# Moving the pieces of neighbouring chunks to other units of a chunk, in a selective-scan block followed by an expert layer

**Trace summary.** One profiled execution on the slowest core, in us unless ns is written; L12 is line 12 of the kernel. 1 busy time (PEld: TensorE's weight loads), 2 busy tenths in 40 slices (PEclk: granted clock), 3 DMA queues, 4 the chain that ended last, 5 costly groups with the idle time before them and its releaser, 6 DMA issues. The chain is left out here.

```text
span 5125.6 us, 73809 instructions
## 1 busy us (share of the span) xinstructions
PE 4743.5 (93%) x25011; PEld 3928.1 (77%) x25011; DVE 3896.7 (76%) x3682; ACT 3578.0 (70%) x7283; POOL 3394.4 (66%) x3845
## 2 busy tenths in 40 slices
PE   7899999999999999999999999998699999999999
PEld 5777777777777777777777777777588888888887
DVE  4999999999999999999999999999732222222221
ACT  7888888988888898888889888988422222222222
POOL 6999999999999999999999999999410000000000
PEclk8999999999999999999999999999799999999999
DMA  2111111111112111111211111111220101010110
GB/s 95 50 55 56 62 60 55 56 57 56 54 59 65 54 54 59 55 56 58 62 55 56 54 59 55 56 63 50 85 74 25 50 25 50 25 50 25 40 35 17
DMA packets 139310, 272.50 MB, mean 53 GB/s; under 512 B 12561, under 2 KB 46225, under 8 KB 138546
## 3 DMA queue, kind: packets, MB, share of 16 engines
q1 hardware_dynamic: 138936, 267.77, 16.3%
HBM read 216.86 MB, written 50.86 MB: 52 GB/s over the span
## 5 line engine op out<-in xcount | busy, mean ns | idle before, releaser
L361 POOL TENSOR_TENSOR dbh<-du,b_rep 128x1020 f32<-128x1020 f32 x1024 | 2415.2, 2359 | 63.0 <-PE h_tok L548 54.2
L1238 DVE TENSOR_TENSOR_SCAN dbh<-da,dbh 128x1024 f32<-128x1024 f32 x1024 | 2319.3, 2277 | 15.2 <-POOL dbh L364 7.8
L967 ACT ACTIVATE da<-delta,neg_a 128x255 f32<-128x255 f32 x4096 | 1702.8, 468 | 264.3 <-DVE dbh L1238 261.1
L548 PE MATMUL h_tok<-ident,dbh 128*128 128x128 f32 x8192 | 1170.7, 283 | 298.3 <-DVE y_t L1249 275.1
L548 PEld LDWEIGHTS h_tok<-ident,dbh 128*128 128x128 f32 x8192 | 941.9, 144 | 570.6 <-DVE dbh L1238 401.0
L1249 DVE SCALAR_TENSOR_TENSOR y_t<-h_tok,c_tok,y_t 128x512 f32<-128x512 f32 x1664 | 1151.7, 733 | 31.2 <-PE h_tok L548 31.1
L511 PE MATMUL ring<-xn,w_big 128*128 128x256 f32 x4096 | 1031.6, 396 | 8.1 <-ACT xn L869 4.4
L1598 DVE SCALAR_TENSOR_TENSOR g_lo<-g,wf,g_hi 128x512 fp32r<-128x512 f32 x256 | 194.3, 759 | 1068.4 <-ACT g_hi L1559 1068.4
L1555 ACT ACTIVATE g<-h_ps,early 128x512 f32<-128x512 f32 x256 | 176.3, 688 | 1014.4 <-PE h_ps L1503 1014.4
L511 PEld LDWEIGHTS ring<-xn,w_big 128*128 128x128 f32 x4096 | 785.0, 200 | 125.1 <-ACT delta L951 16.0
L325 POOL TENSOR_TENSOR cv<-cv,taps 128x512 f32<-128x512 f32 x384 | 491.3, 1280 | 51.1 <-ACT taps L897 38.9
(11 more groups left out here) (124 smaller groups left out, 5177.4 us busy)
## 6 DMA issues: line engine op xcount, KB each, us to landing
b_rep<-b_scr SPq DMA_DIRECT2D x512, 256.0 KB, 3.2
x_t<-in_x SPq DMA_DIRECT2D x32, 512.0 KB, 4.6
x<-in_x SPq DMA_DIRECT2D x32, 512.0 KB, 4.6
x_scr<-x SPq DMA_DIRECT2D x32, 512.0 KB, 4.2
tn_scr<-d SPq DMA_DIRECT2D x32, 512.0 KB, 4.3
tn<-tn_scr SPq DMA_DIRECT2D x32, 512.0 KB, 6.7
x2t<-x_scr SPq DMA_DIRECT2D x32, 512.0 KB, 5.4
out<-x2t SPq DMA_DIRECT2D x16, 1024.0 KB, 5.1
```

The source lines that it names most:

```text
L361: pool.tensor_tensor(slot[:, :, 1:T], du[:, half, :, 1:T], rep, ALU.mult)
L548: mm = pe.transpose(h_tok[:, ts, d * P:d * P + P], dbh[:, unit % HS, d, ts * P:ts * P + P], ident[:, :])
L967: last = act.activation(da[:, unit % DS, d, 1:T], delta[:, k % 2, HT * half + d, 1:T], ACT.Exp, scale=neg_a[:, HT * half + d, n:n + 1])
L1238: dve.tensor_tensor_scan(h, da[:, unit % DS].rearrange("p a t -> p (a t)"), h, 0.0, ALU.mult, ALU.add).then_inc(h_ready, 1)
```

**Old kernel.**

| what | value |
|---|---|
| time, median of 3 runs (lowest to highest) | 5122.34 us (5118.88 to 5123.94) |
| profiled execution: its own time, its span | 5127.43 us, 5125.6 us |
| granted TensorE clock, mean | 0.972 |
| 500 to 616 us: TensorE, VectorE, ScalarE, GpSimd busy, of 116 us | 106.55, 115.80, 102.58, 109.25 us |
| 1500 to 1616 us: the same | 105.99, 115.77, 103.90, 106.56 us |
| 1000 to 2200 us: wait of VectorE's scans for GpSimd | 2.3 us, 11 times |
| start of `centre1` in two chunks that follow each other | 1037.37 and 1150.58 us |

**Reference program.**

```python
# x: 2 images of 512 channels x 4096 tokens; 1024 inner channels, 16 states, 4 taps
xn = layer_norm(channel_norm(x)) * ln_w + ln_b
xin, z = split(xn @ in_proj_w.T)                  # 1024 + 1024
xs = silu(causal_conv(xin, conv_w) + conv_b)      # 4 taps along the tokens
dt, Bm, Cm = split(xs @ x_proj_w.T)               # 32, 16, 16
delta = softplus(dt @ dt_proj_w.T + dt_proj_b)
h = exp(delta_t * A) * h + (delta_t * u_t) * B_t  # for each token, channel and state
y = sum_over_states(h * C_t) + u * D_skip
x = x + (y * silu(z)) @ out_proj_w.T
t = tokens(x)
x = x + experts(layer_norm(t))                    # router, W1, gelu, W2
```

**Modification.** All calls stay; many are issued at another unit, on GpSimd, TensorE and ScalarE, and one on VectorE. In `RING` TURN_C changes places with TB0. The same is done in the first chunk, which is written out apart. The main moves of the loop, each from and to a unit of the same engine's program:

```diff
-        (MEAN1, 2), (Z23, 1), (X_PROJ, 1), (MEAN2, -1), (DT0, 1), (DT1, 1), (TB0, 0), (TURN_C, 1), (TB1, 0),
+        (MEAN1, 2), (Z23, 1), (X_PROJ, 1), (MEAN2, -1), (DT0, 1), (DT1, 1), (TURN_C, 1), (TB0, 0), (TB1, 0),
...
 GpSimd
-   unit 1: first_decay(k, 1)
+   unit 2: first_decay(k, 1)
-   unit 2: make_du(k, 1)
+   unit 4: make_du(k, 1)
-   unit 4: make_carry(k, 1)
+   unit 8: make_carry(k, 1)
-   unit 8: add_tap(k + 1, 0, 0), add_tap(k + 1, 0, 1)
-   unit 10: add_tap(k + 1, 0, 2)
+   unit 7: add_tap(k + 1, 0, 0)
+   unit 9: add_tap(k + 1, 0, 1)
+   unit 11: add_tap(k + 1, 0, 2)
-   unit 12: sum_tokens(k - 2)
+   unit 15: sum_tokens(k - 2)
-   unit 13, 14, 15: add_tap(k + 1, 1, 0), add_tap(k + 1, 1, 1), add_tap(k + 1, 1, 2)
+   unit 12, 14, 14: add_tap(k + 1, 1, 0), add_tap(k + 1, 1, 1), add_tap(k + 1, 1, 2)
-   unit 16, 17, 18: add_tap(k + 1, 2, 0), add_tap(k + 1, 2, 1), add_tap(k + 1, 2, 2)
+   unit 16, 16, 17: add_tap(k + 1, 2, 0), add_tap(k + 1, 2, 1), add_tap(k + 1, 2, 2)
-   unit 24: keep_tail(k + 2)
+   unit 6: keep_tail(k + 1)
-   unit 29: make_du(k + 1, 0), make_carry(k + 1, 0)
+   unit 26: make_du(k + 1, 0)
+   unit 30: make_carry(k + 1, 0)
...
 TensorE
-   unit 3: in_tile(k + 1, 1, 0), in_tile(k + 1, 1, 1)
-   unit 4: turn_back(k - 1, 3), in_tile(k + 1, 2, 0), in_tile(k + 1, 2, 1), in_tile(k + 1, 3, 0)
-   unit 7: out_tile(k - 1, 0, 3), out_tile(k - 1, 1, 0), out_tile(k - 1, 1, 1), in_tile(k + 1, 3, 1)
+   unit 2: in_tile(k + 1, 0, 0), in_tile(k + 1, 0, 1), in_tile(k + 1, 1, 0)
+   unit 3: in_tile(k + 1, 1, 1)
+   unit 4: turn_back(k - 1, 3), in_tile(k + 1, 2, 0)
+   unit 5: in_tile(k + 1, 2, 1), out_tile(k - 1, 0, 0)
+   unit 6: in_tile(k + 1, 3, 0), out_tile(k - 1, 0, 1), in_tile(k + 1, 3, 1), out_tile(k - 1, 0, 2)
...
-   unit 20: x_proj(k + 1, 0), in_tile(k + 1, 11, 1)
-   unit 21: x_proj(k + 1, 1)
-   unit 22: token_mean(k - 1, MEAN2, x2)
-   unit 23: dt_pair(k + 1, 0), dt_pair(k + 1, 1), turn_back(k, 0), turn_c(k + 1)
+   unit 20: x_proj(k + 1, 0), in_tile(k + 1, 11, 0)
+   unit 21: in_tile(k + 1, 11, 1), x_proj(k + 1, 1)
+   unit 22: token_mean(k - 1, MEAN2, x2), dt_pair(k + 1, 0), dt_pair(k + 1, 1)
+   unit 23: turn_c(k + 1)
+   unit 24: turn_back(k, 0)
    unit 25: turn_back(k, 1)
    unit 26 to 31: (not changed)
...
 ScalarE
+   unit 0: square2(k - 2)
    unit 0: first_y(k - 1, 1, 2)
    unit 1: take_z(k, 3)
-   unit 2: rstd2(k - 2)
+   unit 1: rstd2(k - 2)
    unit 2: first_y(k, 0, 0)
    unit 3: affine(k + 1)
-   unit 4: first_exps(k, 1)
+   unit 5: first_exps(k, 1)
-   unit 5: take_xin(k + 1, 0)
-   unit 7: make_tap(k + 1, 0, 0), make_tap(k + 1, 0, 1), make_tap(k + 1, 0, 2)
+   unit 6: take_xin(k + 1, 0), make_tap(k + 1, 0, 0), make_tap(k + 1, 0, 1), make_tap(k + 1, 0, 2)
-   unit 10: take_xin(k + 1, 1)
-   unit 11: make_tap(k + 1, 1, 0), take_x2(k - 1, 0), make_tap(k + 1, 1, 1)
-   unit 12: make_tap(k + 1, 1, 2)
+   unit 9: take_xin(k + 1, 1)
+   unit 10: make_tap(k + 1, 1, 0), make_tap(k + 1, 1, 1)
+   unit 11: make_tap(k + 1, 1, 2)
+   unit 12: take_x2(k - 1, 0)
...
-   unit 23: take_z(k + 1, 1), square1(k + 2)
+   unit 23: take_z(k + 1, 1)
-   unit 26: square2(k - 1)
-   unit 27: first_exps(k + 1, 0)
+   unit 28: square1(k + 2), first_exps(k + 1, 0)
...
 VectorE
-   unit 25: gate(k, 0)
+   unit 26: gate(k, 0)
```

More of the change, by code:

```diff
@@ L74 @@
               (1, XIN0), (1, XIN1), (1, XIN2), (1, XIN3), (1, Z01), (2, MEAN1), (1, Z23), (1, X_PROJ), (1, DT0),
-              (1, DT1), (0, TB0), (1, TURN_C), (0, TB1), (1, Z45), (2, VAR1), (1, DT2), (1, DT3), (1, Z67))
+              (1, DT1), (1, TURN_C), (0, TB0), (0, TB1), (1, Z45), (2, VAR1), (1, DT2), (1, DT3), (1, Z67))
 def ring_order():
@@ L379, in _ @@
             add_tap(0, 3, 2)
-            keep_tail(1)
             make_du(0, 0)
@@ L385, in _ @@
                 inject(0, unit)
-                if unit == 2:
+                if unit == 4:
                     make_du(0, 1)
-                elif unit == 4:
+                elif unit == 6:
+                    keep_tail(1)
+                elif unit == 7:
+                    add_tap(1, 0, 0)
+                elif unit == 8:
                     make_carry(0, 1)
-                elif unit == 8:
-                    add_tap(1, 0, 0)
+                elif unit == 9:
                     add_tap(1, 0, 1)
-                elif unit == 10:
+                elif unit == 11:
                     add_tap(1, 0, 2)
-                elif unit == 13:
+                elif unit == 12:
                     add_tap(1, 1, 0)
@@ L398, in _ @@
                     add_tap(1, 1, 1)
-                elif unit == 15:
                     add_tap(1, 1, 2)
@@ L402, in _ @@
                     add_tap(1, 2, 0)
+                    add_tap(1, 2, 1)
                 elif unit == 17:
-                    add_tap(1, 2, 1)
-                elif unit == 18:
                     add_tap(1, 2, 2)
@@ L411, in _ @@
                     add_tap(1, 3, 2)
-                elif unit == 24:
-                    keep_tail(2)
                 elif unit == 25:
                     first_decay(1, 0)
-                elif unit == 29:
+                elif unit == 26:
                     make_du(1, 0)
+                elif unit == 30:
                     make_carry(1, 0)
@@ L424, in _ @@
                         inject(k, unit)
-                    if unit == 1:
+                    if unit == 2:
                         if scans and not first_of_image(k):
                             first_decay(k, 1)
-                    elif unit == 2:
+                    elif unit == 4:
                         if scans:
                             make_du(k, 1)
-                    elif unit == 4:
+                    elif unit == 6:
+                        if prepare:
+                            keep_tail(k + 1)
+                    elif unit == 7:
+                        if prepare:
+                            add_tap(k + 1, 0, 0)
+                    elif unit == 8:
                         if scans:
                             make_carry(k, 1)
-                    elif unit == 8:
+                    elif unit == 9:
                         if prepare:
-                            add_tap(k + 1, 0, 0)
                             add_tap(k + 1, 0, 1)
-                    elif unit == 10:
+                    elif unit == 11:
                         if prepare:
@@ L441, in _ @@
                     elif unit == 12:
-                        if late:
-                            sum_tokens(k - 2)
-                    elif unit == 13:
                         if prepare:
@@ L449, in _ @@
                             add_tap(k + 1, 1, 1)
+                            add_tap(k + 1, 1, 2)
                     elif unit == 15:
-                        if prepare:
-                            add_tap(k + 1, 1, 2)
+                        if late:
+                            sum_tokens(k - 2)
                     elif unit == 16:
@@ L455, in _ @@
                             add_tap(k + 1, 2, 0)
+                            add_tap(k + 1, 2, 1)
                     elif unit == 17:
-                        if prepare:
-                            add_tap(k + 1, 2, 1)
-                    elif unit == 18:
                         if prepare:
@@ L468, in _ @@
                             add_tap(k + 1, 3, 2)
-                    elif unit == 24:
-                        if normalize:
-                            keep_tail(k + 2)
                     elif unit == 25:
@@ L599, in _ @@
             in_tile(0, 4, 1)
-            in_tile(0, 6, 0)
             in_tile(0, 5, 0)
             in_tile(0, 5, 1)
+            in_tile(0, 6, 0)
             in_tile(0, 6, 1)
@@ L612, in _ @@
             in_tile(0, 10, 1)
-            in_tile(0, 11, 0)
             pe.wait_ge(wrest_in, 48)
             x_proj(0, 0)
+            in_tile(0, 11, 0)
             in_tile(0, 11, 1)
@@ L637, in _ @@
                     in_tile(1, 0, 1)
+                    in_tile(1, 1, 0)
                 elif unit == 3:
-                    in_tile(1, 1, 0)
                     in_tile(1, 1, 1)
@@ L642, in _ @@
                     in_tile(1, 2, 0)
+                elif unit == 5:
                     in_tile(1, 2, 1)
+                elif unit == 6:
                     in_tile(1, 3, 0)
-                elif unit == 7:
                     in_tile(1, 3, 1)
+                elif unit == 8:
+                    in_tile(1, 4, 0)
                 elif unit == 9:
-                    in_tile(1, 4, 0)
                     in_tile(1, 4, 1)
                 elif unit == 10:
-                    in_tile(1, 6, 0)
                     in_tile(1, 5, 0)
@@ L654, in _ @@
                 elif unit == 11:
+                    in_tile(1, 6, 0)
+                elif unit == 12:
                     in_tile(1, 6, 1)
-                elif unit == 12:
+                elif unit == 13:
                     in_tile(1, 7, 0)
@@ L664, in _ @@
                     in_tile(1, 9, 0)
+                elif unit == 18:
```

(111 more changed lines are left out.)

1 line of the change is left out of this document (removed).

**After the run.** About level: a run takes 0.41% more time than it did.

The changed kernel took 5142.22 us, median of six runs (5140.26 to 5143.48), beside 5121.19 us (5115.22 to 5124.85) for the kernel before: ratio 1.0041, 95% interval 1.0028 to 1.0054, so it is slower by about 21 us. The profiled execution took 5141.00 us with a span of 5139.2 us and a mean granted clock of 0.967. The profiled execution of the kernel before (5127.43 us) lay above all six of its timed runs, so the two traces differ by 13.6 us only.

A forecast was written before the change was run, and what follows sets the result against it. VectorE was taken to bound the loop, its waits of 13.5 us in 1200 us giving a ceiling of about 42 us over 3,700 us. 40% of that, 17 us, gave 5122 - 17 = 5105 us, range 5078 to 5138 us.

The forecast's parts named there:

- a gain of 17 us: Over the whole loop: 40% of the ceiling of about 42 us that VectorE's waits left to gain.
- The bound: In the loop, VectorE runs scans and adds back to back; only 13.5 us of waits in 1200 us can be gained.
- the sum: VectorE's waits from 1000 to 2200 us: 11.2 us for TensorE and 2.3 us for GpSimd, the ceiling of a gain.
- VectorE's 2.3 us of waiting for GpSimd: From 1000 to 2200 us, counted in the 13.5 us ceiling of what could be gained.
- The hoped-for gain: VectorE's waits, mostly adds of y waiting for TensorE's transposes, were to shrink by 40% of the ceiling, 17 us.
- 40% of all waits: Share of the ceiling of about 42 us over the loop taken as gain, 17 us.
- The named risk: Second norm's logarithm, moved ahead of unit 2's decay, delays that decay; it was said to fit by 0.2 us.
- the 5140 us: Case where that logarithm holds up decays and the affine: VectorE waits 0.6 us more in some 30 chunks; slower had chance 0.25.
- The eight slow matmuls: In-projection matmuls before the add of unit 31: 3.78 us for eight, where four had taken 1.03 us; TensorE ran behind.

**Why the prediction was wrong.**

The prediction was a gain of 17 us; the measured outcome is a loss of 21 us (5121.19 to 5142.22 us, ratio 1.0041). The main cause is the new order of GpSimd's pieces between units 7 and 18 of a chunk. With the taps put back to their old units and `make_carry` ahead of them, all other moves kept, the kernel took 5119.48 us where the changed kernel took 5150.40 us beside it and the kernel before 5129.17 us. That is 30.9 us for GpSimd's order. VectorE's waits for GpSimd were 38.5 us in the one trace and 0.8 us in the other, its adds' waits for TensorE 19.2 and 24.0 us.

The gain of putting the order back is not the same in every chunk. Of 28 chunks, each from one `centre1` to the next and the first three left out, 16 still took 112.65 to 112.67 us, because the add of unit 23 now waited 0.7 to 0.9 us for TensorE; ten took 111.5 to 112.5 us, and the longest 113.1 us. In the changed kernel beside it no chunk took less than 112.7 us, and eleven took 113.9 to 114.4 us.

**The bound held.** VectorE was said to run scans and adds back to back, so that only its waits can change the time. Its scans kept their length (2277 and 2273 ns), and of the 13.6 us between the two traces 9.7 us are its waits for GpSimd and TensorE.

**The step that failed: GpSimd was left out of the sum.** The prediction counted VectorE's 2.3 us of waiting for GpSimd in 1200 us as something to gain, and then looked for risks on TensorE and ScalarE only. But that was 0.2 us in each of eleven chunks, always ahead of the scan of unit 21: GpSimd delivered just in time in every chunk and had nothing to spare there. The table of the kernel before had a sign of it too: GpSimd was busy 109.25 us of 116, longer than TensorE with 106.55 us. An injection may run only as far ahead as the four slots of `dbh` allow (the tile that injections fill and scans read), and each unit of VectorE takes 3.5 us (1596.92 to 1600.43) against 2.6 us of an injection with its two copies (1558.17 to 1560.74 in the kernel before). Between units 8 and 20 twelve adds of taps of 1.28 us, 15.4 us together, eat up that lead, of which GpSimd gains 0.9 us in a unit. The change, which the prediction priced at nothing here, put about 1 us of `make_carry` into this stretch and one tap more ahead of unit 18, and the scan of unit 18 then waited 1.2 us in nearly every chunk. The 2.04 us that GpSimd waited for ScalarE's first tap, one piece ahead, would have taken in most of `make_carry`; with it there the wait at unit 18 was 0.5 us and the kernel came to 1.0010 of the one before.

The Trainium skill (GPSIMD Engine Reference, section Elementwise — side-by-side cycle accounting) gives 4497 ns for an fp32 `tensor_tensor` add of 2048 elements on GpSimd, about twice what it gives for VectorE. The trace agrees in size: 2.37 us for 1024 elements of delta times u (an estimate from the page's figure is 2.25 us).

**Neither part of GpSimd's order is the whole.** In the changed kernel, `make_carry` moved one piece ahead brought the ratio to 1.0010, and two taps moved back brought it to 1.0017. The changed kernel has 1.0041 and, in another group of runs, 1.0043, so the one recovered about three quarters of the loss and the other three fifths: together more than the whole, so the two do not add up. I had expected the taps alone to give next to nothing, because the wait would only go on to unit 21; it did go on, to units 20 and 21, but with 0.7 us of the 1.2 us.

**The hoped-for gain came, and more of it than forecast.** The waits of the adds for TensorE fell from 31.1 to 9.9 us, by two thirds where 40% of all waits had been taken. But part of that is no merit of TensorE's new order: in the old kernel with GpSimd's order alone they fell to 12.3 us as well. While VectorE waits for GpSimd, TensorE catches up, so the two waits partly replace each other. With the order of `make_carry` and the taps out of the way, the moves that are left bring 9.7 us over the kernel before (5129.17 to 5119.48 us, ratio 0.9982, 0.9972 to 0.9991). Most of them are TensorE's and ScalarE's, but GpSimd's moves outside units 7 to 20 and VectorE's one are among them, and `make_carry` stands three units later than before; none of these was tried by itself.

**The named risk fitted, as it was worked out.** The logarithm of the second norm, now ahead of the decay of unit 2, was to hold that decay up and to leave it 0.2 us to spare. It did just that: it waited 1.00 us for TensorE and began at 1539.70, the decay ran from 1540.46 to 1542.12, and the scan that needs it began at 1542.41, without a wait and with 0.3 us to spare. From 1000 to 2200 us no scan waited for ScalarE. So it is chance that the 5140 us, which the prediction gave for the case that this logarithm delays VectorE, lie near the measured time.

**What stays open.** GpSimd's order alone cost the old kernel 0.21%, the whole change 0.43%, though the other moves bring a gain when GpSimd is put back. Some of the difference is TensorE's: the adds' waits were 12.3 us with GpSimd's order alone and 19.2 us in the changed kernel beside it. But the changed kernel had only 9.9 us of them in its first trace, so these waits differ that much between two executions of one kernel. In the changed kernel `dt_pair`, at unit 22 now, waits for the bank that `centre2` reads at unit 23, 17.4 us of weight loads' waits from 1000 to 2200 us that the kernel before has not; whether that is what makes the add of unit 23 late, once GpSimd no longer is, was not tried. The row of the changed kernel (total us, times, longest us):

```profile
PEld ring L537 <- DVE d L1277: 17.4, 11, 1.6
```

**What to carry to other kernels.**

A wait of the limiting engine that is short but comes in every round at the same place says that the engine it waits for has no slack there. A piece moved into the stretch ahead of it then costs much of its own length: the 1 us of `make_carry` was worth 0.7 us of that wait in the changed kernel and 0.5 us in the old one. In time the wait can cost less than that, where a wait for another engine shrinks meanwhile. When pieces are moved between engines' programs, add up for each helper the work between two places where it last waited, against the lead that its buffers allow. And put pieces ahead of a wait that is there anyway, not behind it.

The Trainium skill (Perfetto Trace Analysis, section Optimization Strategy) says that the same gap repeating on the engine that should be saturated can mean too few buffers for the next tile. Here the repeating gap of 1.2 us went away with the same four slots, by the order of the helper's work alone.

**What was not expected of the hardware.**

TensorE's granted clock also fell inside this loop, in which TensorE is busy 106.55 of 116 us. In the kernel before, the end of some chunks shows it. Each row has a stretch, its length, the busy us of TensorE, its weight loads, VectorE, ScalarE and GpSimd, each with its instructions, then the granted clock, DMA share and GB/s:

```profile
1630.00:1636.00 6.00, 5.00 (x29) 3.76 (x28) 6.00 (x6) 5.33 (x12) 5.91 (x9) 1.00 0.00 0
1636.00:1643.00 7.00, 7.00 (x21) 5.39 (x21) 7.00 (x5) 5.47 (x10) 5.34 (x8) 0.53 0.20 62
```

Nearly all of the second stretch ran at 1.2 GHz of 2.4, after one with 1.0 us of idle time in six, and the add of unit 31 behind it waited 1.62 us. The eight slow matmuls from which the prediction read that TensorE ran behind are such a stretch: all of them ran at a granted clock of 0.50.

```profile
1074.00:1077.78 3.78, 3.78 (x10) 2.96 (x10) 3.78 (x4) 3.55 (x6) 3.48 (x6) 0.50 0.12 40
```

What made the clock fall is not shown. The same place one chunk earlier (111.51 us before) has the same idle time in front, and the clock stayed up:

```profile
1518.49:1524.49 6.00, 5.00 (x29) 3.76 (x28) 6.00 (x6) 5.33 (x12) 5.90 (x9) 1.00 0.00 0
1524.49:1531.49 7.00, 6.79 (x39) 5.71 (x40) 7.00 (x5) 6.96 (x14) 6.99 (x8) 1.00 0.23 61
```

From 1000 to 2200 us, chunks whose clock did not fall at this place took 111.5 us (1490.54 to 1602.05, scan to scan) or, with a shorter wait elsewhere, 112.2 us; those whose clock did took 113.1 to 113.2 us. Over a whole run the mean granted clock does not tell which kernel is faster: the old kernel with GpSimd's new order alone had 0.976 to 0.978 and took 5139.39 us, the changed kernel with GpSimd's order put back had 0.961 to 0.963 and took 5119.48 us.
